# A small Gelu first on ScalarE, and the first batch normalised before the second batch's statistics

## The edit

One activation is put first on ScalarE: a Gelu of the 128x4 tile `mhalf` into a tile that nothing reads. It needs the first GpSimd memset. On VectorE the call that normalises the first batch moves ahead of the call that takes the second batch's statistics.

```diff
         mhalf = sb("mhalf", [P, NT])
+        tables = sb("tables", [P, NT])
...
+            act.wait_ge(const_ok, 1)
+            act.activation(tables[:, :], mhalf[:, :], ACT.Gelu)
             transposed_weight(0, w1T, w1_ps)
             x_for_ffn(0, 0)
             transposed_weight(1, w2T, w2_ps)
...
             x_statistics(0)
+            normalised(0, 0, x_sb)
             x_statistics(1)
-            normalised(0, 0, x_sb)
             normalised(0, 1, x_sb)
 
             dve.wait_ge(wT_ok, 1)
```

## What the kernel has to compute

```python
def _layernorm(x, axis=-1, eps=1e-05):
    m = jnp.mean(x, axis=axis, keepdims=True)
    v = jnp.var(x, axis=axis, keepdims=True)
    return (x - m) / jnp.sqrt(v + eps)

def ffn(x, W1, b1, W2, b2, scale):            # H = 512, D = 128
    lt = jax.lax.dynamic_slice_in_dim(x, 1, 16, axis=1)
    even = lt[:, ::2, :]
    odd = lt[:, 1::2, :]
    m1 = (even[:, :4, :, None] * odd[:, :4, None, :]).reshape(Bx, Hx, Dx)
    m2 = (even[:, 4:, :, None] * odd[:, 4:, None, :]).reshape(Bx, Dx, Hx)
    h = x @ W1.T + scale * einsum('bsd,bhd->bsh', x, m1) + b1
    h = jax.nn.gelu(h, approximate=False)
    return h @ W2.T + scale * einsum('bsh,boh->bso', h, m2) + b2

x = x + 0.5 * ffn(_layernorm(x), ...)
x = x + attention(_layernorm(x), ...)
x = x + 0.5 * ffn(_layernorm(x), ...)
```

## The kernel as it stood

| what | value |
|---|---|
| time, median of 3 runs | 232.08 us (231.98 to 232.19) |
| the profiled execution, its own time | 231.85 us |
| its span | 230.1 us |
| PE busy | 205.6 us (89%) |
| DVE busy | 194.6 us (85%) |
| ACT busy | 144.1 us (63%) |
| POOL busy | 106.3 us (46%) |
| first batch's statistics on DVE | 4.59 to 6.08 us |
| second batch's statistics on DVE | 6.63 to 8.12 us |
| spread of the even rows on PE (L792) | 10.10 to 12.01 us |
| first up product on PE (L819) | 13.87 to 17.57 us |
| four Gelus of the first batch on ACT (L682) | 16.37 to 18.79 us |

### Profiler output for the unedited kernel

One profiled execution on the slowest core, in us unless ns is written; L12 is line 12 of the kernel. 1 busy time (PEld: TensorE's weight loads), 2 busy tenths in 40 slices (PEclk: granted clock), 3 DMA queues, 4 the chain that ended last, 5 costly groups with the idle time before them and its releaser, 6 DMA issues.

```text
span 230.1 us, 6004 instructions
## 1 busy us (share of the span) xinstructions
PE 205.6 (89%) x1754; PEld 106.5 (46%) x1754; DVE 194.6 (85%) x776; ACT 144.1 (63%) x255; POOL 106.3 (46%) x211
## 2 busy tenths in 40 slices
PE   0598999998997899989999998999998999999993
PEld 0557668465333233333443333533334334479763
DVE  5889969758987999999999999999999998837611
ACT  2253463632249788878678878687787796840540
POOL 3544325192383776967354446244532687303000
PEclk9999999999999999999999999999999999999998
DMA  6642206558044202661122022012200024102411
GB/s 191 164 184 93 94 0 213 175 155 280 3 140 140 71 20 63 200 199 51 37 68 71 2 71 69 14 59 69 69 2 2 4 95 124 63 0 70 116 46 46
DMA packets 21055, 20.33 MB, mean 88 GB/s; under 512 B 2086, under 2 KB 19884, under 8 KB 21036
## 3 DMA queue, kind: packets, MB, share of 16 engines
q1 hardware_dynamic: 20208, 19.57, 26.8%
q10 hardware_dynamic: 828, 0.53, 0.8%
HBM read 12.52 MB, written 7.37 MB: 86 GB/s over the span
## 4 chain that ended last, share of the span: by engine, by line
PE 64%; DVE 19%; issue 6%; ACT 4%; POOL 4%; DMA 2%; DVEq 0%; SPq 0%; POOLq 0%; ACTq 0%
PE PS L951 13%; PE PS L893 11%; PE PS L841 11%; PE PS L819 10%; DVE PS L1206 8%; PE PS L917 5%; DVE nmax L1206 3%; PE PS L807 2%; DMA x_sb<-in_L_attn_x 2%; PE PS L976 2%; POOL PT L606 2%; PE PS L935 2%; PE PS L855 1%; DVE xn L1114 1%; PE PS L863 1%
## 5 line engine op out<-in xcount | busy, mean ns | idle before, releaser
L1206 DVE CUSTOM_DVE_ANT_0 PS<-PS,causal 128x512 f32<-128x512 f32 (+3 forms) x256 | 116.4, 530 | 6.0 <-PE PS L893 4.9
L704 ACT ACTIVATE PT<-PS 128x512 f32<-128x512 f32 x160 | 87.0, 596 | 17.5 <-PE PS L917 15.8
L606 POOL TENSOR_SCALAR_AFFINE_SELECT PT<-PT 128x512 f32<-128x512 f32 x64 | 39.4, 635 | 45.1 <-ACT PT L704 44.7
L893 PE MATMUL PS<-kb,qb 48*128 48x512 bf16 (+3 forms) x256 | 54.2, 301 | 4.9 <-DVE nmax L1206 3.4
L917 PE MATMUL PS<-qb,kb 51*128 51x128 bf16 (+3 forms) x256 | 52.7, 301 | 0.3 <-ACT PT L704 0.2
L951 PE MATMUL PS<-PT,v_st 128*32 128x256 f32 (+2 forms) x640 | 50.3, 390 | 2.0 <-ACT yT_raw L739 1.7
L893 PEld LDWEIGHTS PS<-kb,qb 48*128 48x128 bf16 x256 | 18.1, 94 | 44.3 <-DVE nmax L1206 28.0
L1206 DVE DVE_READ_ACCUMULATOR2_ANT nmax<- 128x1 f32 x256 | 37.0, 144 | 0.0
L518 POOL TENSOR_TENSOR rstd<-var_eps,mhalf 128x4 f32<-128x4 f32 x12 | 12.8, 1070 | 40.3 <-DVE var_eps L1104 40.2
L841 PE MATMUL PS<-w2e,hT 128*128 128x128 f32 x256 | 31.2, 276 | 0.0
L841 PEld LDWEIGHTS PS<-w2e,hT 128*128 128x128 f32 x256 | 30.2, 192 | 2.1 <-issue 2.0
(11 more groups left out here) (94 smaller groups left out, 204.2 us busy)
## 6 DMA issues: line engine op xcount, KB each, us to landing
even_bc<-even_rows SPq DMA_DIRECT2D x8, 512.0 KB, 3.6
qb<-q_rows SPq DMA_DIRECT2D x32, 96.0 KB, 2.3
kb<-k_rows SPq DMA_DIRECT2D x32, 96.0 KB, 2.4
q_rows<-qp SPq DMA_DIRECT2D x4, 384.0 KB, 2.9
k_rows<-kp SPq DMA_DIRECT2D x4, 384.0 KB, 2.7
x_sb<-in_L_attn_x SPq DMA_DIRECT2D x4, 256.0 KB, 5.5
q_rows<-qp SPq DMA_DIRECT2D x4, 256.0 KB, 3.1
k_rows<-kp SPq DMA_DIRECT2D x4, 256.0 KB, 3.0
```

Of the source, the lines that this page charges most:

```text
L606: pool.affine_select(out=part, in_=part, compare_op=ALU.is_ge, fill=0.0, base=0, pattern=[[0, 4], [1, P]], channel_multiplier=-1).then_inc ...
L704: act.activation(PT[:, j % 2, c * 512:(c + 1) * 512], e_bank(j, c), ACT.Exp).then_inc(exp_done, 1)
L893: return pe.matmul(dst, rows_of(qb, hh, j, ROWS)[:, i * P:w], rows_of(kb, hh, j, ROWS)[:, 0:w])
L1206: return dve.tensor_tensor_reduce(out=src, in0=src, in1=causal[:, T - src.shape[1]:T], scale=-1.0, scalar=-NEG, op0=ALU.add, op1=ALU.min, ...
```

## Expected

The prediction took the first 19 us, where VectorE, GpSimd and ScalarE feed TensorE, to set the end. Late w1e delays b_rows and the first down product (near 19.25 us): 232.08 + 0.85 = 232.9 us, range 232.2 to 233.4 us.

## Measured

New time over old: 1.004, so close to no change.

The changed kernel takes 232.74 us (median of 10 runs, 232.44 to 234.0) against 231.94 us of the kernel before in 10 runs beside it: ratio 1.004, 95% interval 1.0022 to 1.0057, so it is slower, by 0.80 us between the medians. The profiled execution is one of the two longest (233.99 us, span 232.2 us). In it TensorE's clock drops once in the attention, as in no other profile of this document; the drop is told at the end. Most others have spans of 230.7 to 231.1 us, against 230.1 us in the profile of before. What follows lies before that drop.

What follows compares the result with a forecast made beforehand.

Steps and rivals of the forecast that it cites:

- What moves the start of the first down product moves the end: TensorE from 18.36 us on: it runs almost without a gap, so a delayed start passes in full to the end.
- The Gelu's table load is off the path, worth nothing: ScalarE's start: the 1.28 us table load moves into idle time and was given no gain.
- TensorE waits for GpSimd's bias rows, not for ScalarE as the profile names: First down product at 18.36 us: GpSimd's b_rows, ending at 18.21 us, came last; the first Gelu ended near 17 us.
- The weights w1e come 0.9 us late: VectorE behind the second batch's normalising: w1e begins near 13.05 us instead of 12.13, 0.9 us late.
- Normalising beside GpSimd's copies takes 1.79 us, not 1.12: VectorE's second batch: four operations take 1.79 us, to 12.75; at 1.12 us, w1e is 0.25 us late, kernel 232.3 us.
- TensorE's up products end at 17.6 to 17.8 us: TensorE before the first down product: without the load it would start at this end, 0.6 us earlier.
- the rival: First down product waits for ScalarE's Gelus: starts 0.6 us earlier, kernel 231.5 us; faster by over 0.2% given 0.09.

## Review

### Why the prediction was right, and where a step was off

The main cause of the loss is VectorE's new order. It leaves VectorE idle for 1.13 us during the second rstd (GpSimd's step from the second batch's variance to its scale), where before it was normalising the first batch. The up weights of the first batch, w1e, which VectorE makes behind the second batch's normalising, come 0.75 us late (12.88 us instead of 12.13). This passes through the third batch's statistics on VectorE and its rstd on GpSimd to the bias rows b_rows that GpSimd makes next, the last thing that TensorE waits for before its first down product. That product starts at 19.11 us instead of 18.36, and the kernel takes 0.80 us more. The new order alone, without the small Gelu, took 232.73 us against 231.89.

- **What moves the start of the first down product moves the end.** Right. The span minus that start is 211.7 to 211.8 us in seven profiles: before (230.1 − 18.36), Gelu alone (230.2 − 18.47), order alone (230.9 − 19.10), the changed kernel with TensorE kept busy (230.9 − 19.14), and with the bias rows moved ahead of the third rstd, in the old order (229.2 − 17.42), the new one (229.2 − 17.39), and the new one with TensorE kept busy (230.9 − 19.12). The profile of the changed kernel itself gives 213.1 us, 1.3 us more, which fits its drop of the clock in the attention (to 0.50 between 82 and 84 us).
- **The Gelu's table load is off the path, worth nothing.** Right: with the small Gelu alone the kernel took 231.89 us, as before, though its Gelus started 0.47 us earlier. The load itself takes 1.28 us, as the Trainium skill states in "ScalarE: Activation LUTs", section "What ACT_TABLE_LOAD costs" (about 1283 ns whatever the set). The same place adds a drain of about 1380 ns for a switch; here the profile shows the Gelu 0.01 us behind the load's end (15.08 + 1.28, Gelu at 16.37) and the load 0.07 us behind the end of the matmuls that it waited for (15.01 to 15.08 in the chain of waits). So this trace does not agree with the drain, on a ScalarE that was idle ahead of the load.
- **TensorE waits for GpSimd's bias rows, not for ScalarE as the profile names.** Right, and shown: with the bias rows' steps moved ahead of the third rstd and the Gelus where they were, the first down product started at 17.42 us instead of 18.36 and the kernel took 230.70 us. The prediction had it from the code: the wait asks for the first Gelu, which ended at 17.06 us (16.37 + 0.69), while the profile's chain of waits runs through the third, up to 18.22 us.
- **The weights w1e come 0.9 us late.** The mechanism was right and the term a little too large: 0.75 us. The sum gave 10.95 us for the end of the second rstd, measured 10.91, and 12.75 us for the end of the second batch's normalising, measured 12.71. The next instruction, odd_s, already started at 12.63 us: VectorE's instructions overlap here by 0.08 us, which adding durations misses. The prediction's own terms add up to 12.98 us, not to its 13.05; w1e began at 12.88. The forecast loss of 0.85 us stands against 0.80 measured, and the forecast of 232.9 us against 232.74; most of that gap is in the time of the kernel before, 232.08 us in the three runs that the forecast started from and 231.94 in the ten runs beside the changed kernel.
- **Normalising beside GpSimd's copies takes 1.79 us, not 1.12.** Right: 1.76 us, and 1.11 us for the first batch, which has no copy beside it. One of the four operations, the first, took 994 ns against 335 of the median. It started at 10.95 us, beside two copies of GpSimd (10.87 to 11.27 and 11.22 to 11.85 us), and ended 0.09 us behind the second. With the bias rows moved ahead of the third rstd in the old order, the second copy waited for a transfer until 10.46 us, and no normalising operation before 18 us took more than 419 ns. The Trainium skill says in "SBUF — State Buffer", section "SBUF: two separate sides", that a VectorE operation in a 2-port mode, or with two inputs in SBUF, and a GpSimd operation take a shared pair of ports as an exclusive lock, and that the later one blocks until the whole instruction of the other is over. The end of the long operation right behind GpSimd's copies agrees; in which mode it ran, no run here shows. Without this term the forecast would have been 232.3 us.
- **TensorE's up products end at 17.6 to 17.8 us.** This was said for the rival only, in which TensorE waits for ScalarE, and it failed. In the changed kernel the first batch's up products ran until 18.95 us, because the first ones ran at half speed (weight loads of 0.34 us against 0.19), and they ended beside the bias rows (18.97). With matmuls of a constant keeping TensorE busy ahead of them, the up products took 3.70 us, TensorE waited 1.86 us for the bias rows, and the kernel still took 232.65 us. So the bias rows alone account for the start at 19.11 us. That the slow up products did not add to the time was luck: the prediction gave TensorE's clock no term. Had they been as slow as in the changed kernel with the bias rows early and TensorE kept busy, 5.23 us, they would have ended at 19.34 us. The down product starts 0.16 us before that end where nothing else holds it (17.42 against 17.58 us), so it would have started near 19.18 us; this is an estimate, 0.07 us later than measured.

The order gave TensorE its first normalised batch 0.7 us earlier, at 8.48 us instead of 9.19, and that was worth nothing: TensorE's next input, the second batch, came later.

### What to carry to other kernels

When two engines work on two batches in turn, here VectorE on the statistics of one while GpSimd makes the rstd of the other, finishing one batch first takes that overlap away. Look at which batch's result the next wait really needs before reordering for the earliest first result. Where the profile names a releaser, hold the named instruction against the count that the wait asks for; here it named the third Gelu for a wait that asks for the first, and the step that TensorE really waited for stood on another engine. An instruction taken out of a gap that another wait ends is worth nothing, and the wait that does end it, here six small steps that could have ended over 4 us earlier, is the change to make: moved ahead, they took 1.19 us off the kernel before. In the new order the same move left half of the runs near 230.8 us and half above 232.1 us.

### What the runs showed of the hardware

TensorE's speed in the first 20 us differs between the profiles. The first batch's up products, the same eight instructions, took 3.70 us in the kernel before, 4.84 in the changed one, 4.30 with the small Gelu alone, 5.05 with the new order alone, 3.70 with the bias rows early in either order, 3.70 with TensorE kept busy, and 5.23 with both. The kernel before and the one with the small Gelu give TensorE the same program, and it had sat idle alike ahead of its first transposes (1.38 and 1.58 us), so the difference is not all in the kernels. The granted clock shows this only in part. For the changed kernel it reads

```profile
14.00:16.00 2.00, 2.00 (x5) 1.00 0.26 87
16.00:17.00 1.00, 1.00 (x3) 1.00 0.95 360
```

(stretch, PE busy and instructions, granted clock, DMA share, GB/s), that is full clock, while the timeline of its weight loads in the same stretch says otherwise:

```profile
15.13 0.34 PEld L822 LDWEIGHTS PS<-xT,w1e 128*128 128x128 f32 x1 [0.52 <-issue]
15.98 0.34 PEld L822 LDWEIGHTS PS<-xT,w1e 128*128 128x128 f32 x1 [0.52 <-issue]
16.65 0.19 PEld L822 LDWEIGHTS PS<-xT,w1e 128*128 128x128 f32 x1 [0.33 <-issue]
```

0.34 us is what a weight load took at a recorded 0.50 in the profile with TensorE kept busy and the bias rows early (at 15.07 and 15.92 us), and 0.19 us at full clock. So these instructions of the changed kernel must have run at 1.2 GHz until about 16.5 us, and the record's 1.00 does not show it; early in a span the durations are the better witness. Only in the profile with both changes did the record show a fall in the first 20 us. What decides when the clock rises or falls there wasn't isolated: idle gaps of 1.41 and 1.85 us were followed by full speed, one of 2.17 us by the fall.

In the attention of the changed kernel's profiled execution the clock fell as well, though TensorE had been idle for no longer than 0.82 us at a time since 74 us (same columns):

```profile
78.00:80.00 2.00, 1.42 (x13) 1.00 0.50 147
80.00:82.00 2.00, 1.57 (x14) 0.82 0.16 50
82.00:84.00 2.00, 2.00 (x20) 0.50 0.00 0
```

Such executions take 1.3 us more (span 232.2 us with its down product at 19.11 us, where 230.9 would follow from it). Runs with the same mark, 1.1 to 1.5 us above their kernel's median at a mean granted clock of 0.991, were 2 of the 10 runs of the changed kernel, 1 of 6 with the new order alone and 2 of 12 with TensorE kept busy. Of the kernel before, 1 of 24 runs had it (233.18 us) and none of 23 others; one of the ten beside the changed kernel, 233.09 us, has no clock on record. None of the 16 runs with the small Gelu alone or with the bias rows early in the old order had it. The medians are hardly moved by them. Whether the later start makes them more frequent stays open.
